# Three graph layers as one stage with weights beside the sums, and a scan's eight additions in four twos

## The diff under test

The phases of the three layers (`dense_sums`, `transform`) become one phase, `dense_layers`; the single layer uses it too. Weights are applied to a stretch's five tiles during steps 3 to 7 of the next stretch, rows go to one of two SBUF buffers in place of the table, self loops are added to the counts, and ScalarE copies the sums out of PSUM. The refresh ahead of the three layers keeps its rows in SBUF and neither stores nor turns them. In the scan, the additions and products go in four twos in other places. The removed body of `dense_sums` is left out below (the listing above has it).

```diff
@@ -1002,75 +1002,146 @@
                     add(rounds, u)
 
 
+def dense_layers(nc, name, k, counts, layers, table=None):
+
+    W, R, DIFFS, EARLY, LATE = NP // NG, 5, 4, 3, 8
+    H, TILES, BANKS = W // 2, G, 2 * KD
     parts = ((0, 1), (1, 5), (5, 15), (15, NT))
+    PASSES = len(layers) * NG
+    turned = [l for l, (mode, _, _) in enumerate(layers) if mode != "sums"]
+    chained = len(layers) > 1
     with Phase(nc, name) as ph:
+        near, wld = ph.sems("near", R, "hardware"), ph.sem("wld", "hardware")
+        xld = ph.sems("xld", len(parts), "hardware") if table is not None else None
+        diffed, looped, multiplied, summed, taken, transformed, freed, scaled, passed = (
+            ph.sem(n) for n in ("diffed", "looped", "multiplied", "summed", "taken", "transformed", "freed", "scaled", "passed"))
+        cu, diff, tmp = ph.sb("cu", [P, R, W], U16), ph.sb("diff", [P, DIFFS, W]), ph.sb("tmp", [P, 2, D])
+        wsb, bb = ph.sb("w", [P, len(turned), KD, D]), ph.sb("bb", [P, len(turned), D])
+        xs = [ph.sb("xs", [P, NT, D]) if table is not None else k.y]
+        if chained:
+            xs.append(ph.sb("xn", [P, NT, D]))
+        pa, pz = ph.ps("pa", [P, BANKS, 512]), ph.ps("pz", [P, 4, 512])
+
+        def outputs(n):
+
+            l, p = divmod(n, NG)
+            return [(turned.index(l) * NT + p * TILES + j, l, p * TILES + j) for j in range(TILES)] if l in turned else []
+
+        def steps():
+
+            for n in range(PASSES):
+                for s in range(NT):
+                    yield n, s, n * NT + s
+
         with nc.Block() as b:
             @b.sync
             def _(sp):
                 numbers = [sp.alloc_register(f"{name}_final{j}") for j in range(R)]
+                with sp.Fori(0, len(layers)) as l:
+                    with sp.Fori(0, NG) as p:
+                        for s in range(NT):
+                            if s % R == 0:
+                                sp.load(numbers, k.final[0:1, s:s + R])
+                                slots = [sp.snap(r, min_val=0, max_val=Tally.GROUPS - 1) for r in numbers]
+                            sp.wait_ge(diffed, (l * NG + p) * NT + s + 2)
+                            sp.sem_inc(passed, 1)
+                            sp.dma_start(cu[:, s % R, :], counts[ds(slots[s % R] * P, P), ds(p * W, W)]).then_inc(near[s % R], 16)
+
+            @b.scalar
+            def _(a):
+                if table is not None:
+                    for (t, n), s in zip(parts, xld):
+                        a.dma_start(xs[0][:, t:n, :], table[t * P:n * P, :].rearrange("(t p) d -> p t d", p=P)).then_inc(s, 16)
+                for i, l in enumerate(turned):
+                    _, w, bias = layers[l]
+                    a.dma_start(wsb[:, i, :, :], w.rearrange("(k p) n -> p k n", p=P)).then_inc(wld, 16)
+                    a.dma_start(bb[:, i, :], bias.partition_broadcast(P)).then_inc(wld, 16)
+                for n in range(PASSES):
+                    l, p = divmod(n, NG)
+                    if l:
+                        a.wait_ge(transformed, outputs(n - NG)[-1][0] + 1)
+                    for q in range(BANKS):
+                        if q < BANKS - 1:
+                            a.wait_ge(summed, n * (BANKS - 1) + q + 1)
+                        else:
+                            a.wait_ge(multiplied, NT * (n + 1))
+                        a.copy(k.t[:, q // 2, p * W + q % 2 * H:p * W + (q % 2 + 1) * H], pa[:, q, 0:H]).then_inc(taken, 1)
+                a.wait_ge(wld, 32 * len(turned))
+                for s in xld or ():
+                    a.wait_ge(s, 16)
 
             @b.vector
             def _(v):
                 v.sem_inc(diffed, R)
 
+                def output(i, l, t):
+                    w = turned.index(l)
+                    v.wait_ge(transformed, i + 1)
+                    rows = pz[:, i % 4, 0:D]
+                    if layers[l][0] == "keep":
+                        v.scalar_tensor_tensor(k.y[:, t, :], rows, k.dinv[:, t:t + 1], bb[:, w, :], ALU.mult, ALU.add).then_inc(freed, 1)
+                        return
+                    if i >= 2:
+                        v.wait_ge(scaled, i - 1)
+                    v.scalar_tensor_tensor(tmp[:, i % 2, :], rows, k.dinv[:, t:t + 1], bb[:, w, :], ALU.mult, ALU.add).then_inc(freed, 1)
+                    v.wait_ge(freed, i + 1)
+                    v.tensor_scalar(xs[(l + 1) % 2][:, t, :], tmp[:, i % 2, :], 0.0, k.dinv[:, t:t + 1], ALU.max, ALU.mult).then_inc(scaled, 1)
+
+                v.wait_ge(wld, 32 * len(turned))
+                loops = 0
+                for n, s, m in steps():
+                    v.wait_ge(near[s % R], 16 * (m // R + 1))
+                    if m >= DIFFS:
+                        v.wait_ge(multiplied, m - DIFFS + 1)
+                    own = s // TILES == n % NG
+                    done = looped if own else diffed
+                    if s:
+                        v.tensor_tensor(diff[:, m % DIFFS, :], cu[:, s % R, :], cu[:, (s - 1) % R, :], ALU.subtract).then_inc(done, 1)
+                    else:
+                        v.tensor_copy(diff[:, m % DIFFS, :], cu[:, 0, :]).then_inc(done, 1)
+                    if own:
+                        loops += 1
+                        block = diff[:, m % DIFFS, ts(s % TILES, P)]
+                        v.wait_ge(looped, loops)
+                        v.tensor_tensor(block, block, k.ident[:, :], ALU.add).then_inc(diffed, 1)
+                    if n and LATE <= s < LATE + TILES:
+                        for o in outputs(n - 1)[s - LATE:s - LATE + 1]:
+                            output(*o)
+                for o in outputs(PASSES - 1):
+                    output(*o)
 
             @b.tensor
             def _(pe):
+                def transform(n, j):
+                    for i, l, t in outputs(n)[j:j + 1]:
+                        pe.wait_ge(taken, BANKS * (n + 1))
+                        if i == 0:
+                            pe.wait_ge(wld, 32 * len(turned))
+                        if i >= 4:
+                            pe.wait_ge(freed, i - 3)
+                        for q in range(KD):
+                            mm = pe.matmul(pz[:, i % 4, 0:D], k.t[:, q, ts(t, P)], wsb[:, turned.index(l), q, :], start=q == 0, stop=q == KD - 1)
+                        mm.then_inc(transformed, 1)
+
+                for n, s, m in steps():
+                    l, p = divmod(n, NG)
+                    if l == 0 and p == 0 and xld and s in [t for t, _ in parts]:
+                        pe.wait_ge(xld[[t for t, _ in parts].index(s)], 16)
+                    if l and p == 0:
+                        pe.wait_ge(scaled, (l - 1) * NT + s + 1)
+                    pe.wait_ge(diffed, m + 1 + R)
+                    rows = P if s < NT - 1 else LAST
+                    for q in range(BANKS):
+                        if n and s == 0:
+                            pe.wait_ge(taken, BANKS * (n - 1) + q + 1)
+                        mm = pe.matmul(pa[:, q, 0:H], xs[l % 2][0:rows, s, ts(q // 2, P)], diff[0:rows, m % DIFFS, ts(q % 2, H)], start=s == 0, stop=s == NT - 1)
+                        if s == NT - 1 and q < BANKS - 1:
+                            mm.then_inc(summed, 1)
+                    mm.then_inc(multiplied, 1)
+                    if n and EARLY <= s < EARLY + TILES:
+                        transform(n - 1, s - EARLY)
+                for j in range(TILES):
+                    transform(PASSES - 1, j)
 
 
 def transform(nc, name, k, acc, w, mode, bias=None, table=None):
@@ -2717,6 +2788,7 @@
     H2 = TC // 2
     C0, S0, N0 = 1, 4, 6
     FIRST, REST = range(STEP // 2), range(STEP // 2, STEP)
+    TWOS = [range(j, j + 2) for j in range(0, STEP, 2)]
     HN = NP // 2
     with Phase(nc, "mx") as ph:
         ga = GraphAttention(nc, k, ph, lists, table, kl_rows, k.ag)
@@ -2918,9 +2990,12 @@
                             pair = (c * (STATES // 4) + n) * 2 + p
                             d = c * (STATES // 4) + n
                             ga.look_up(pe, d + N0, p)
-                            ga.products(pe, *preceding(d + N0, p), FIRST)
+                            before = preceding(d + N0, p)
+                            ga.products(pe, *before, TWOS[0])
+                            ga.products(pe, *before, TWOS[1])
                             state_sums(pair, 0)
-                            ga.products(pe, *preceding(d + N0, p), REST)
+                            ga.products(pe, *before, TWOS[2])
+                            ga.products(pe, *before, TWOS[3])
                             ga.top(pe, d + N0, p)
                             ga.tell(pe, d + N0, p)
                             state_sums(pair, 1)
@@ -3190,16 +3265,18 @@
                             pair = (t * (STATES // 4) + n) * 2 + p
                             before = preceding(d + N0, p)
                             ga.one_hots(v, d + N0, p)
+                            tiles = ga.tiles(v, *before)
```

(37 more changed lines are left out.)

## The program it belongs to

```python
# block L1_gnn: three layers, block L2_gnn: one layer
src = concat([edge_index[0], loops]); dst = concat([edge_index[1], loops])
dinv = where(deg > 0, rsqrt(deg), 0.0)
h = layernorm(x)
for l in range(3):                        # L2_gnn: once, no relu, then batch norm
    t = h @ W[l]
    msg = t[src] * (dinv[src] * dinv[dst])[:, None]
    h = relu(segment_sum(msg, dst, N) + b[l])

# block L3_gnn: graph attention, and a state-space scan over the sorted nodes
agg = segment_sum(proj[src] * attn[:, :, None], tgt, n)
def step(h, t):
    dA_t, dBx_t, C_t = t
    h = dA_t * h + dBx_t
    return h, h @ C_t
_, y = lax.scan(step, zeros((256, 16)), (dA, dBx, Cm))
```

## The kernel as it stood

| what | before |
|---|---|
| time, median of 3 (lowest to highest) | 6807.84 us (6806.7 to 6811.88) |
| profiled execution: its time, its span | 6811.85 us, 6810.0 us |
| busy over the span: PE, PEld, DVE, ACT, POOL | 77%, 53%, 52%, 37%, 25% |
| sums of the four layers, L1072 | 4000 instructions, 2110.5 to 4146.8 us |
| scan rounds, L3186 to L3204 | about 4998 to 5851 us, 40 rounds |
| weights of the single layer, L1131: from tile to tile after 4160 us | 0.86 us |
| weighing a row, L2625 | 4 ScalarE instructions of 334 ns |

### One profiled run, no edit

One profiled execution on the slowest core, in us unless ns is written; L12 is line 12 of the kernel. 1 busy time (PEld: TensorE's weight loads), 2 busy tenths in 40 slices (PEclk: granted clock), 3 DMA queues, 4 the chain that ended last, 5 costly groups with the idle time before them and its releaser, 6 DMA issues. The chain is left out here.

```text
span 6810.0 us, 92695 instructions
## 1 busy us (share of the span) xinstructions
PE 5275.5 (77%) x22856; PEld 3618.9 (53%) x22948; DVE 3525.6 (52%) x7644; ACT 2526.6 (37%) x6013; POOL 1708.6 (25%) x1614
## 2 busy tenths in 40 slices
PE   6939988999796989998999596665756666417787
PEld 3526664444684666666788465453334444214476
DVE  9837777878544343444000335323588888664211
ACT  7947765666230000002233101222455555312343
POOL 5877770000011000001111300254344444110012
PEclk9979999999797999998999798787667777658888
DMA  1113333333353232320366421464234444310045
GB/s 29 22 25 101 102 99 119 152 151 152 126 177 111 70 98 69 99 61 33 107 194 192 127 76 32 121 179 158 63 103 124 124 124 124 90 51 2 26 143 173
DMA packets 427960, 702.48 MB, mean 103 GB/s; under 512 B 74002, under 2 KB 325404, under 8 KB 427164
## 3 DMA queue, kind: packets, MB, share of 16 engines
q1 hardware_dynamic: 340732, 501.22, 22.9%
q0 software_dynamic: 74016, 186.25, 10.2%
q10 hardware_dynamic: 13056, 13.11, 0.6%
HBM read 521.25 MB, written 178.85 MB: 103 GB/s over the span
## 5 line engine op out<-in xcount | busy, mean ns | idle before, releaser
L1072 PE MATMUL a_pa<-a_diff,a_xs 128*128 128x320 f32 (+1 forms) x4000 | 1094.7, 436 | 42.2 <-DVE a_diff L1054 42.2
L1072 PEld LDWEIGHTS a_pa<-a_diff,a_xs 128*128 128x128 f32 (+1 forms) x4000 | 762.1, 191 | 374.1 <-issue 66.2
L1713 POOL DMA_INDIRECT e_xb<-table,source x188 | 181.3, 964 | 2386.9 <-issue 1927.0
L1052 DVE TENSOR_TENSOR a_diff<-a_cu 128x640 f32<-128x640 uint16 x480 | 396.0, 825 | 592.3 <-PE a_pa L1072 573.2
L2558 POOL DMA_INDIRECT mx_at_rows<-heads,mx_at_ix x416 | 508.7, 1223 | 662.4 <-PE mx_at_pa L2604 556.4
L995 PE MATMUL ty_pc<-ty_ohr,ty_ohl 128*128 128x512 bf16 (+1 forms) x3325 | 656.9, 356 | 7.9 <-DVE ty_ohl L934 3.1
L1670 ACT ACTIVATE e_h<-e_phid,e_b 128x256 f32<-128x256 f32 (+1 forms) x760 | 333.1, 438 | 688.0 <-PE e_phid L1628 670.6
L1691 DVE TENSOR_TENSOR e_ys<-e_py,e_bl 128x256 f32<-128x256 f32 x188 | 79.9, 425 | 969.2 <-PE e_py L1640 969.2
L969 ACT CAST ty_new<-ty_pc 128x512 uint16<-128x512 f32 x854 | 449.8, 542 | 266.4 <-PE ty_pc L995 266.4
L1628 PE MATMUL e_phid<-e_xt,e_w 128*128 128x256 f32 (+1 forms) x2800 | 525.3, 345 | 2.9 <-ACT e_xt L1658 2.9
L1640 PE MATMUL e_py<-e_wl,e_h 128*128 128x256 f32 x2288 | 512.4, 379 | 0.0
(11 more groups left out here) (611 smaller groups left out, 8340.5 us busy)
## 6 DMA issues: line engine op xcount, KB each, us to landing
counts<-ty_snap SPq DMA_DIRECT2D x122, 800.0 KB
a_cu<-counts SPq DMA_DIRECT2D x500, 160.0 KB, 2.2
mx_work<-bc SPq DMA_DIRECT2D x160, 320.0 KB, 3.4
e_w<-in_L_ffn_W SPq DMA_DIRECT2D x33, 1024.0 KB
e_wl<-in_L_ffn_W SPq DMA_DIRECT2D x32, 1024.0 KB
e_wl<-in_L_ffn_Wd SPq DMA_DIRECT2D x32, 1024.0 KB
ybuf<-e_ys POOLq DMA_DIRECT2D x78, 256.0 KB
e_w<-in_L_ffn_w SPq DMA_DIRECT2D x16, 1024.0 KB
```

The source lines that it names most:

```text
L1052: v.tensor_tensor(diff[:, m % DIFFS, :], cu[:, s % R, :], cu[:, (s - 1) % R, :], ALU.subtract).then_inc(diffed, 1)
L1072: mm = pe.matmul(pa[:, p % 2, 2 * h + q, 0:H], xs[0:n, s, ts(h, P)], diff[0:n, m % DIFFS, ts(q, H)], start=s == 0, stop=s == NT - 1)
```

## Timing with the edit

Change in run time: -2.2%.

The changed kernel takes 6663.32 us (median of 8, 6658.39 to 6666.38) against 6809.9 us for the kernel before in the same runs: ratio 0.9784, 95% interval 0.9773 to 0.9794, or 146.6 us less. The two profiled executions have spans of 6810.0 and 6665.8 us, 144.2 us apart.

| stretch, from the two traces | before | after | difference |
|---|---|---|---|
| three layers: first sum to the next phase's weight load | 2110.5 to 3040.3 = 929.8 | 2105.9 to 2965.8 = 859.9 | -69.9 |
| single layer: last scaled rows to the batch norm's first product | 3861.9 to 4179.3 = 317.4 | 3785.6 to 4102.7 = 317.1 | -0.3 |
| scan: first to last zero product around the 40 rounds | 4998.4 to 5849.1 = 850.7 | 4919.1 to 5701.6 = 782.5 | -68.2 |
| all the rest | | | -5.8 |

A forecast was written before the change was run, and what follows sets the result against it. The prediction took TensorE to bound the three-layer stretch and VectorE the scan. Its terms summed as 63 + 7 − 3 + 45 = 112 us gained, so 6696 us, range 6650 to 6745.

The forecast's parts named there:

- the scan's term: Scan: VectorE waits 70.7 us for products as four additions meet two buffers; in twos each pair is ready beforehand, 45 us gained.
- Layers, forecast 70: Three-layer stretch: TensorE's 53 us hole closes at both boundaries, less 21.5 of weights, 63 for two; warm starts, no store, about 7.
- Single layer, forecast 3 us lost: Single layer: weights in line and a five-tile tail leave 7 us, but VectorE waits for weights behind the table; 3 us lost.
- The step behind that term: Scan: the first pair comes about 1.5 us earlier, right when ScalarE has scaled its second row, so some waiting stays.
- The strongest way to the other side: Scan: earlier additions wait on ScalarE's rows in all 40 rounds, 4 us each, losing 160, about 6900 us; slower had 0.03.

## Review

### Why the prediction was right, and where its size was off

The main cause of the measured 146.6 us is two removals of about equal size, each shown by runs and traces: the holes on TensorE between the three layers (69.9 us in the traces, 74 by a kernel with the scan's two fours put back), and VectorE's waits for products in the scan (70.7 us before, 3.9 now; the scan's stretch is 68.2 us shorter in the traces, 73 by the same comparison). The forecast was 112 us and 6696 us. The direction and both mechanisms were right; the size of the scan's term was not.

- **Layers, forecast 70: two holes closed, less their weights, 63, and about 7 for faster starts and a store that goes.** Right. The holes of 53.0 and 53.5 us (the second is 75 − 10.36 − 11.10 us of its three windows) are gone, but the weights of 25 tiles still cost 21.5 us at each boundary, which leaves 31.5 and 32.0 us. The other 6.4 us of the stretch are mostly the starts of layers two and three: before, the first 12 instructions took 6.1 and 6.3 us, where 12 take 3.2 in the steady state (eight in 2.15 us). The granted clock shows why. At the first boundary of the kernel before it fell to 0.50, the lower of TensorE's two levels (1.2 and 2.4 GHz), while TensorE stood idle for 10.6 us ahead of the first sum, and it was back at 1.00 some 5.5 us after that sum's start (us, PE busy, PEld busy, PEclk, DMA share, GB/s):

```profile
2425.00:2430.00 5.00, 0.00 (x0) 0.00 (x0) 0.83 0.26 82
2430.00:2435.00 5.00, 0.00 (x0) 0.00 (x0) 0.50 0.90 302
2435.00:2440.00 5.00, 3.46 (x7) 2.31 (x8) 0.50 1.06 353
2440.00:2445.00 5.00, 5.00 (x17) 3.39 (x16) 0.81 0.79 248
2445.00:2450.00 5.00, 5.00 (x20) 3.54 (x19) 1.00 0.31 91
```

In the changed kernel it stays at 1.00 across the boundary. With the store to the table away (3.6 us) the sum is 73.5. That the weights stay a cost wherever they stand was tested: with all 25 tiles in one piece at each boundary, and phases, table and turning still away, the kernel took the same (ratio 0.9785 to the kernel before, against 0.9784).
- **Single layer, forecast 3 us lost.** The forecast gained 7 us behind the last sum, and had the weights land 15 us after the load's issue where the first sum had come after 8, so 7 lost; these two would cancel, and the 3 us had no row behind them. Measured, the parts did cancel: the first sum came 20.2 us after the last rows were scaled, before 11.4, so 8.8 lost; from there to the batch norm it took 296.9 us, before 306.0, so 9.1 gained. Most of the gain is the tail: from the last sum to the batch norm's first product it took 32.0 us before and 6.5 now, while 20 tiles of weights (17.2 us) moved between the sums. The loss is a wait: VectorE's first difference waited for a bias issued behind the 3.28 MB table on one queue. The Trainium skill ("DMA: Bandwidth & Descriptors", section "Queues, rings and completion order") says that one DMA engine takes the descriptors of a ring in order; the trace agrees, with 15.7 us from the issue of the table at 3789.14 to VectorE's start on the bias at 3804.84.
- **Scan, forecast 45, measured 68.2.** This is the term that was mis-sized: 23 of the 32 us between forecast and traces. The mechanism was right. Four additions in a row meet two product buffers, so the third product can't start before the first addition has ended; in pairs, TensorE fills both buffers while VectorE does other work. With the additions in fours again but at the new places the waits came back (61.4 us of waits for products, 6722 us), and with the first two pairs moved back to later places they stayed away (4.5 us, 6659 us). So the grouping counts. The place changed the waits by 9.5 us at most (fours at the old places waited 70.9).
- **The step behind that term** is that the first pair would come "right when ScalarE has scaled its second row, so some waiting stays", which kept 25 of the 70.7 us of waits. I had counted a row as four times the 334 ns that the profile gives one instruction, 1.34 us. In the trace 16 such instructions, four rows, take 3.91 us:

```profile
5134.69 3.91 ACT L2696 ACTIVATE mx_at_rows<-mx_at_rows 128x64 f32<-128x64 f32 x16
```

That is 0.98 us a row, as each instruction starts before the one ahead is finished in the profile's count. The trace of the kernel before had it already:

```profile
5217.19 3.92 ACT L2625 ACTIVATE mx_at_rows<-mx_at_rows 128x64 f32<-128x64 f32 x16
```

The second row was ready 1.96 us after 5134.69, at 5136.65, more than a microsecond ahead of VectorE, whose scan ended at 5137.84; so it was in all 40 rounds. The Trainium skill ("Perfetto Trace Analysis", section "Optimizing Scalar/DVE Operations") puts the data-access overhead of a ScalarE instruction on SBUF at about 93 ns and says that a profiled latency counts about twice that, since half of it overlaps with the next instruction; the trace agrees, with 334 ns shown and 244 from one start to the next, 90 less. The row's time is not the whole error: even at 1.34 us a row the second would have been ready at 5137.37, ahead of VectorE, so the waits that I kept had no row behind them. TensorE itself waited for scaled rows for 2.4 us in all 40 rounds (idle by what ended it):

```profile
L2675 PE MATMUL mx_at_pa<-mx_at_rows,mx_at_oh 128*128 128x260 f32 x644 | 216.4, 457 | 147.2 <-DVE y_sb L2613 113.8 <-DVE y_sb L2611 29.6 <-ACT mx_at_rows L2696 2.4
```

So of 25 us that I kept as residual waits, 3.9 were there:

```profile
5138.17 0.48 DVE L2611 SCALAR_TENSOR_TENSOR y_sb<-y_sb,mx_at_fall,mx_at_pa 128x260 f32 x1 [0.34 <-PE mx_at_pa L2675]
5138.80 0.42 DVE L2613 TENSOR_TENSOR y_sb<-y_sb,mx_at_pa 128x260 f32 x1
...
5140.62 0.98 DVE L2613 TENSOR_TENSOR y_sb<-y_sb,mx_at_pa 128x260 f32 x2
...
5145.89 0.97 DVE L2613 TENSOR_TENSOR y_sb<-y_sb,mx_at_pa 128x260 f32 x2
...
5149.09 0.98 DVE L2613 TENSOR_TENSOR y_sb<-y_sb,mx_at_pa 128x260 f32 x2
```

A whole round of the changed kernel: its four pairs, with one wait of 0.34 us. That wait was not for a row either. TensorE came to the pair's first product only at 5136.87, behind other products:

```profile
5136.61 0.41 PE L2651 MATMUL mx_at_gl<-mx_at_tgt,mx_at_oht 128*128 x8
5136.87 1.43 PE L2675 MATMUL mx_at_pa<-mx_at_rows,mx_at_oh 128*128 128x260 f32 x4
```

- **The strongest way to the other side** (each round held up by ScalarE's rows, about 6900 us) did not come: the rows were ready ahead of VectorE in every round.
- **What stays open.** Some 2 us of the difference between the traces lie in phases that the change doesn't touch, no more than runs of one kernel differ. What the phase ends, the table, the turning and the slower starts were each worth in the layers isn't shown, only their sum. The late start of the single layer wasn't tried without its wait for the weights.

### What to carry to other kernels

When one engine fills n buffers and another drains them, drain in groups of n with other work of the draining engine between the groups. Here, with two buffers, groups of four waited 61 to 71 us in 40 rounds, at either place, and groups of two about 4, with as little as 1.55 us of other work between them. Moving work of the bound engine beside its other work wins nothing by itself (the weights of 25 tiles in one piece or spread gave the same time); look for the phase ends, round trips through memory and slow starts around it, since those are what goes away. When deciding whether a row will be ready in time, take the distance between starts of a run of short instructions, not the duration of one.

### What the runs showed of the hardware

A ScalarE instruction of 128 x 64 counts 334 ns in the profile and takes 244 ns in a row of sixteen (3.91 us); one of 128 x 640 counts 817 ns and starts 0.72 us after the one ahead. An fp32 product of 128 x 320 is two instructions of 432 ns in the profile, but a step of four such products takes 2.15 us, 0.54 each. A block of 25 weight tiles between two runs of sums neither lowered the granted clock (1.00 in both windows) nor left a gap. An idle time of 10.6 us of TensorE did lower it, to 0.50, and the first 12 instructions behind it took 6.1 us in place of 3.2.
